# Column scores of an attention layer added by ScalarE out of PSUM, in place of VectorE

## What was changed

Per group, the one VectorE operation on 128x256 that adds the column scores to `ps_e` becomes four ScalarE activations on 128x64, each with the column score as its bias. They stand behind the two exponentials of the attended rows. The leaky ReLU moves to the head of VectorE's step, and the counts of `ps_e_read` become four per group. ScalarE's projection waits for TensorE's product (`bc_done`) in place of the read of the scores.

```diff
             def projected(g, j):
                 act.wait_ge(wh_done, G * g.number + j + 1)
-                after(act, ps_e_read, g.number - 1)
+                after(act, bc_done, g.number - 1)
                 after(act, att_done, G * (g.number - 2) + j + 1)
...
+            def scores(g):
+                act.wait_ge(bc_done, g.number + 1)
+                after(act, max_ready, g.number)
+                for j in range(G):
+                    v.activation(ee[:, j, :], ps_e[:, j * S:(j + 1) * S], ACT.Identity,
+                                 bias=whs[g.slot2][:, j, D + 1:D + 2]).then_inc(ps_e_read, 1)
...
                 if k % 2 == 0 and Group(q, k - 4).exists(NG):
                     gate_exp(Group(q, k - 4))
+                if here.exists(NG):
+                    scores(here)
                 if old.exists(NG):
                     x1_turned(old, 0)
...
-            def scores(g):
+            def leaky_relu(g):
                 c3.begin(g.number)
-                w2c = whs[g.slot2][:, :, D + 1:D + 2].to_broadcast([P, G, S])
-                dve.wait_ge(bc_done, g.number + 1)
-                v.tensor_tensor(ee[:], ps_e[:, 0:G * S].rearrange("p (j s) -> p j s", j=G), w2c, ALU.add)\
-                    .then_inc(ps_e_read, 1)
-
-            def leaky_relu(g):
-                dve.wait_ge(ps_e_read, g.number + 1)
+                dve.wait_ge(ps_e_read, G * (g.number + 1))
...
                 if here.exists(NG):
-                    scores(here)
+                    leaky_relu(here)
                 if after_next.exists(NG):
                     stats1(after_next, 0)
-                if here.exists(NG):
-                    leaky_relu(here)
-                if after_next.exists(NG):
                     stats1(after_next, 1)
...
             def penalties(g):
-                after(pe, ps_e_read, g.number)
+                after(pe, ps_e_read, G * g.number)
...
             def ranks(g):
-                pe.wait_ge(ps_e_read, min(2 * g.pair + 5, NG) if g.known else 2 * g.pair + 5)
+                pe.wait_ge(ps_e_read, G * (min(2 * g.pair + 5, NG) if g.known else 2 * g.pair + 5))
```

## What the kernel has to compute

```python
# x (128, 64, 256), adj (128, 64, 64)
h  = layernorm(x)
Wh = h @ W                                     # (b, 64, 256)
e  = Wh @ a[:256] + swapaxes(Wh @ a[256:], 1, 2)
e  = leaky_relu(e, 0.2)
p  = softmax(where(adj > 0.5, e, -9e15), axis=1)
x  = x + elu(p @ Wh)
t  = layernorm(x)
top2 = top_k(t @ Wg + bg, 2); g = softmax(top2 values)
y  = sum over experts of g * ((silu(t @ W1) * (t @ W3)) @ W2)
out = x + y
```

## Where the time went without the edit

| | before |
|---|---|
| time, median of 3 | 881.78 us |
| profiled execution | 884.13 us |
| its span | 882.3 us |
| busy PE (TensorE) | 799.8 us (91%) |
| busy DVE (VectorE) | 609.0 us (69%) |
| busy POOL (GpSimd) | 490.4 us (56%) |
| busy ACT (ScalarE) | 372.1 us (42%) |

### Profiler output for the unedited kernel

One profiled execution on the slowest core, in us unless ns is written; L12 is line 12 of the kernel. 1 busy time (PEld: TensorE's weight loads), 2 busy tenths in 40 slices (PEclk: granted clock), 3 DMA queues, 4 the chain that ended last, 5 costly groups with the idle time before them and its releaser, 6 DMA issues.

```text
span 882.3 us, 23214 instructions
## 1 busy us (share of the span) xinstructions
PE 799.8 (91%) x6536; PEld 693.7 (79%) x6537; DVE 609.0 (69%) x1695; ACT 372.1 (42%) x744; POOL 490.4 (56%) x491
## 2 busy tenths in 40 slices
PE   7898879788883399999999999999999999999993
PEld 6676667666663299999999899889899998899982
DVE  6899998899888656666656665566575575566652
ACT  3675664575652143333333333333343343333330
POOL 4324888688876745545545355355365454455554
PEclk9998896898755599999999999999999999999997
DMA  6454666565544633323324223233233232233221
GB/s 168 118 163 151 206 192 195 181 195 180 185 140 150 207 104 94 112 71 107 108 79 109 73 85 96 74 97 94 78 102 99 66 114 75 81 105 105 77 66 61
DMA packets 76174, 105.02 MB, mean 119 GB/s; under 512 B 19534, under 2 KB 58574, under 8 KB 76114
## 3 DMA queue, kind: packets, MB, share of 16 engines
q1 hardware_dynamic: 56434, 52.63, 22.5%
q0 software_dynamic: 19104, 50.63, 16.9%
q10 hardware_dynamic: 576, 1.07, 0.3%
HBM read 60.58 MB, written 45.53 MB: 120 GB/s over the span
## 4 chain that ended last, share of the span: by engine, by line
PE 57%; DVE 19%; issue 9%; DMA 8%; POOL 2%; ACT 1%; DVEq 1%; SPq 1%; POOLq 1%; ACTq 0%
PE bank L1472 11%; PE bank L1474 11%; PE bank L1473 11%; PE bank L1499 6%; PE bank L1500 6%; PE bank L1501 5%; DMA xs<-out_dram,yidx 3%; PE bank L1459 3%; DVE wmax L1038 2%; DVE wall L1054 2%; DVE uu L920 2%; DVE stats L873 2%; DVE x1s L923 2%; DMA out_dram<-xs,yidx 1%; DVE stats L867 1%
## 5 line engine op out<-in xcount | busy, mean ns | idle before, releaser
L1472 PE MATMUL bank<-rows,wall 128*128 128x256 f16 (+1 forms) x1136 | 298.9, 268 | 0.9 <-DVE xs L1237 0.9
L1474 PE MATMUL bank<-rows,wall 128*128 128x256 f16 (+1 forms) x1136 | 298.9, 268 | 0.0
L1473 PE MATMUL bank<-rows,wall 128*128 128x256 f16 (+1 forms) x1136 | 298.8, 268 | 0.0
L653 POOL DMA_INDIRECT out_dram<-xs,yidx x128 | 129.7, 1013 | 161.4 <-DVE xs L1260 134.7
L792 ACT ACTIVATE exh<-xs 128x512 f16<-128x512 f32 (+1 forms) x142 | 86.4, 609 | 285.0 <-DVE xs L1237 285.0
L644 POOL DMA_INDIRECT xs<-out_dram,yidx x128 | 137.3, 1073 | 82.6 <-DMA out_dram<-xs,yidx 37.1
L591 POOL DMA_INDIRECT disp<-rows,idx x128 | 134.3, 1049 | 57.4 <-issue 51.0
L1260 DVE SCALAR_TENSOR_TENSOR xs<-bank,gate,xs 128x256 f32<-128x256 f32 (+1 forms) x142 | 65.2, 469 | 121.3 <-DMA xs<-out_dram,yidx 107.1
L1499 PE MATMUL bank<-wall,exh 128*128 x540 | 147.3, 273 | 0.5
L1500 PE MATMUL bank<-wall,exh 128*128 x540 | 147.2, 273 | 0.0
L1501 PE MATMUL bank<-wall,uu 128*128 x540 | 147.2, 273 | 0.0
(11 more groups left out here) (206 smaller groups left out, 1166.0 us busy)
## 6 DMA issues: line engine op xcount, KB each, us to landing
wst<-in_L_ffn_W_dram SPq DMA_DIRECT2D x24, 512.0 KB
x1s<-disp SPq DMA_DIRECT2D x36, 260.0 KB, 2.9
xs<-in_x_dram SPq DMA_DIRECT2D x16, 512.0 KB, 5.0
out_dram<-x1s SPq DMA_DIRECT2D x16, 512.0 KB, 5.4
whs<-disp SPq DMA_DIRECT2D x28, 260.0 KB, 2.9
adjs<-in_adj_dram SPq DMA_DIRECT2D x16, 128.0 KB, 4.9
disp<-rows,idx POOLq DMA_INDIRECT x128, 4.0
xs<-out_dram,yidx POOLq DMA_INDIRECT x128, 2.8
```

The source lines that it names most:

```text
L653: v.indirect_dma_start(out_rows, bass.IndirectOffsetOnAxis(ap=tokens_of(t)[:, j:j + 1], axis=0), yr[t % 2][:, j, :], None, bounds_check=T - 1,
L1472: v.matmul(dst, hi, xh[:, k, :], start=(k == 0), stop=False)
L1473: v.matmul(dst, hi, xl[:, k, :], start=False, stop=False)
L1474: last = v.matmul(dst, lo, xh[:, k, :], start=False, stop=(k == KD - 1))
```

## Measured

Run time went up by 1.0%.

With the change the kernel takes 893.23 us (median of 16 runs, 886.39 to 895.67) against 882.83 us (16 runs, 879.51 to 888.2). The ratio is 1.0104, with a 95% interval of 1.0083 to 1.0126: about 9 us are lost where about 3 us were forecast as a gain. The profiled execution took 891.61 us with a span of 889.8 us, 7.5 us above the span before.

A forecast was written before the change was run, and what follows sets the result against it. VectorE was taken to bound the attention stage; about eight groups saving 0.4 us, 3.2 us, plus a few tenths, less some 0.5 us, summed to about 3.2 us. Forecast: 878.6 us, range 874.0 to 882.6 us.

The forecast's parts named there:

- VectorE sets the pace: Attention stage: VectorE, busy 21.31 of 22 us, was taken as the limit, so time saved there should reach the end.
- The leaky ReLU then finds its input ready: Attention stage: ScalarE's four score pieces were to be done while VectorE was still in the weight maximum or the routing.
- They fit: ScalarE after the second exponential: four pieces of about 0.3 us, some 1.2 us in all, fit into 2.66 us of idleness.
- The way in which the forecast feared to be wrong: ScalarE's extra 1.2 us delays turned x1, projections and next diagonal in half the groups by 0.5 us net, giving 886 us.
- The sum of 3.2 us: Attention stage, total gain: about eight groups with 0.4 us, a few tenths from the others, less some 0.5 us.
- only eight of the 16 groups in full: Attention stage: about eight groups gain 0.4 us each; in every second step the saving mostly becomes a longer weight-scale wait.
- the first groups, put at a loss of 0.5 us: Start of the attention stage: nothing hides ScalarE's four pieces there, so some 0.5 us is subtracted from the gain.
- The expert stage keeps its length: Expert stage, after attention: it runs at TensorE's rate and its length does not change.

## Review

### Why the prediction was wrong

**The main cause.** The change released TensorE's rank products (the small products of `ranks`, in every second step) earlier, and TensorE then ran the attention stage at half clock for much longer. The rank products share a PSUM bank with the scores, so their start hangs on whoever reads the scores; ScalarE reads them sooner than VectorE did. With the change as made the kernel is slower, 1.0104 of the kernel before (1.0083 to 1.0126). With the change as made but the rank products held until VectorE's leaky ReLU it is 0.9967 (0.9937 to 0.9997). Each is against the kernel before in its own runs. That wait is the only difference, and it is worth about 12 us. This much is shown. That the time goes through the clock is what the traces say, though no run changed the clock alone: from 100 to 240 us the granted clock is 0.76 in the changed kernel and 0.89 in the held one; a pair of steps of the changed kernel (two groups of tokens) takes 29.99 us at a clock of 0.90, 34.34 us at 0.75; and the products at half clock stand on the chain that ended last, among them 2.01 us of attention and 1.90 us of penalties. The mean clock alone does not rank the kernels: before the change it was 0.84 in its one trace, and a variant of the changed kernel, with the second projection copied out earlier, had 0.83 and took 1.0112 of the time before.

**The step that failed** is the silent one: that TensorE, since it has slack in the attention stage, is left as it was ("VectorE sets the pace"). The diff changed two of its waits, and the forecast costed the diff by the work it moves and not by the waits it loosens. TensorE's stall of up to 5.4 us was at the rank products, ahead of two projections that ran without a break; the clock was low for some 7 us there and back at 2.4 GHz when the attention product came, which took 1.13 us. It had fallen during the stall, about 1 us before the rank products (199.8 and 200.8 us). With the rank products early it fell some 2.5 us behind them (206.6 and 204.1 us; the two falls are worked out from mean clocks of 0.90 from 199 to 200 us before and 0.80 from 206 to 207 us after), while TensorE was at work on the first of these projections and before its stall of 2.34 us, and stayed at 1.2 GHz for 17 us, over the attention product (2.08 us), the penalties (1.97 us) and the diagonal product (1.22 us). These stand between one step's softmax and the next step's scores, so that VectorE came to wait for them: 12.4 us for ScalarE's scores, which themselves waited 14.2 us for TensorE.

**"The leaky ReLU then finds its input ready"** holds at full clock only. At half clock the input came 2.16 us late.

**"They fit", the four pieces in ScalarE's idle time,** was right in substance. They took 0.93 us, not 1.2 us. Added to the kernel before, with nothing saved, four such operations gave 1.0023 (0.9995 to 1.0052). The way in which the forecast feared to be wrong, ScalarE delaying the projections, for 886 us, is thus worth about 2 us, perhaps nothing, and not the main cause.

**The sum of 3.2 us** fits what is left once the rank products are held: the kernel is then 0.9967 of the kernel before, or 2.9 us of 882.83 us less, with an interval from 0.3 to 5.6 us. An early pair of steps shortened by 0.99 us (30.98 to 29.99), a later one by 0.24 us (31.35 to 31.11). Eight pairs of that would give, as an estimate, between 2 and 8 us. That VectorE's lighter load is what gave it is not shown, for the clock in these pairs rose too (0.89 to 0.94 and 0.95), and two terms of the sum were off, so part of the fit is luck. The sum counted only eight of the 16 groups in full because VectorE was said to wait 0.49 us for the weights' scale in every second step; in the trace before it waited for it in two of its eight arrivals, 0.29 and 0.49 us. And the first groups, put at a loss of 0.5 us, lost 1.8 us from the first score extreme, the one that VectorE finds for the softmax, to the third (20.92 us before, 22.74 us with the rank products held), of which all but 0.3 us was made up by the fifth (49.78 and 50.11 us).

**"The expert stage keeps its length"** nearly held: from its first product to the end 579.3 us before and 580.6 us after.

What stays open is why the clock stays low so long when the rank products start early, and what makes it fall: the stall of 2.34 us came after the fall. Two changes of where the stall lands (the second projection copied out earlier, 1.0112; a wait ahead of the last two projections, 1.0086) left the loss in place, and no run isolates what in TensorE's order brings the clock back.

### What to carry to other kernels

When an operation moves to another engine, list every wait that counts its semaphore, on all engines, and ask what now starts earlier; here an engine with slack ran at a lower clock after it started sooner. A stall of TensorE cost least here where it came well ahead of the products that others wait for; a wait that looks like waste, as the 20.0 us at the rank products, may be holding the order in place. Compare TensorE's busy time at equal instruction counts: if it grows, read the granted clock first.

### What the hardware showed

Half clock outlasted full occupation in the records. This is the changed kernel by windows:

```profile
200.00:210.00 10.00, 6.86 (x51) 5.42 (x52) 9.47 (x26) 7.59 (x23) 8.56 (x8) 0.83 0.56 185
210.00:220.00 10.00, 10.00 (x30) 6.96 (x30) 9.47 (x29) 4.85 (x10) 5.81 (x7) 0.50 0.70 219
```

TensorE stands as busy for all of the 10 us from 210 to 220 us, and the granted clock is 0.50 throughout; in the 10 us ahead it had been busy for 6.86 us. Being busy in the records did not bring the clock back here. The stretch of 17 us is much longer than the waits near it: 0.80 us ahead of the rank products at 204.11 us, and 2.34 us that ended at 209.65 us, when the clock had already been down for 3 us.

The Trainium skill, page "TensorE: Matmul & The Clock Gate", section "HAM oscillation — how this bites in real kernels", says that idle gaps of TensorE make its clock fall and that work after the gap then starts slow. The traces agree in part: in the kernel with the rank products held, 3.52 us of waiting were followed by a clock of 0.90 in the next 17 us; in the changed kernel the clock fell ahead of the 2.34 us. The rule does not rank the kernels: the one with the rank products held waits 20.0 us in all at them, the changed one 5.0 us, and the first is faster by about 12 us; and ten added products per pair of steps made neither the changed kernel nor the one before faster (1.0160 and 1.0153 of the kernel before).
